# The first loads in another order, batch 1 prepared inside the first unit, and the first stacks copied from the part tiles

## The edit

The prologue prepares batch 0 alone. The small constants that fold the query weights are loaded ahead of the mask and the context, and ScalarE issues none of its loads until the context has landed. The stacks of the first four heads of batch 0 are copied on chip from the part tiles, 24 transfers of 16 partitions, issued by SyncE, GpSimd and ScalarE; the other heads go by way of DRAM as before. The loads of batch 1 come last in the prologue, its preparation starts at step 0 of the first unit, that of batch 2 goes from step 5 to step 8, and `load_consts` from step 2 to step 4.

```diff
--- before.py
+++ after.py
@@ -225,7 +225,8 @@
         pa_pool, pa_dve, pa_dve2 = sem("pa_pool"), sem("pa_dve"), sem("pa_dve2")
         key_done, bias_row_done = sem("key_done"), sem("bias_row_done")
         ka_spilled, bias_spilled, qa_spilled = sem("ka_spilled"), sem("bias_spilled"), sem("qa_spilled")
-        late_stacked = sem("late_stacked")
+        first_stacked, late_stacked = sem("first_stacked"), sem("late_stacked")
+        first_keys_in = sem("first_keys_in")
         keep_done, keys_masked, key_rounded, key_res_done = (sem("keep_done"), sem("keys_masked"), sem("key_rounded"),
                                                              sem("key_res_done"))
         pa_stats, pa_rstd, pa_norm = sem("pa_stats"), sem("pa_rstd"), sem("pa_norm")
@@ -281,11 +282,11 @@
 
             weights = [(n // 2 * 4 + n % 2 + 1, "weights", n) for n in range(E * NC // 2)]
             run(-1, beside((0, "fold_queries", 0), (0, "load_x", 0), (0, "load_context", 0), (0, "prep_a", 0),
-                           (3, "load_x", 1), (5, "load_context", 1), (5, "stack_a", 0), (0, "load_va", 0),
-                           (8, "spread_va", 0), (8, "prep_a", 1), (9, "fold_rest", 0)))
-            run(0, beside((2, "load_consts", 0), (13, "gates", 0), (0, "load_x", 2), (3, "load_context", 2),
-                          (5, "prep_a", 2), (4, "stack_a", 1), (9, "load_va", 1), (12, "load_x", 3),
-                          (14, "load_context", 3), (15, "empty_rows", 0)))
+                           (5, "stack_a", 0), (5, "load_va", 0), (8, "spread_va", 0),
+                           (4, "first_keys", 0), (9, "first_queries", 0), (9, "fold_rest", 0), (9, "load_x", 1), (9, "load_context", 1)))
+            run(0, beside((4, "load_consts", 0), (13, "gates", 0), (0, "prep_a", 1), (4, "load_x", 2),
+                          (7, "load_context", 2), (8, "prep_a", 2), (STACK_AT, "stack_a", 1), (9, "load_va", 1),
+                          (12, "load_x", 3), (14, "load_context", 3), (15, "empty_rows", 0)))
             run(1, beside((0, "prep_a", 3), (9, "load_va", 2), (0, "spread_va", 1), (STACK_AT, "stack_a", 2), (10, "end_a", 0)))
             run(2, beside((9, "load_va", 3), (0, "spread_va", 2), (0, "prep_b", 0), (STACK_AT, "stack_a", 3), (10, "end_a", 1)))
             run(3, beside((0, "spread_va", 3), (0, "prep_b", 1), (STACK_AT, "stack_b", 0), (10, "end_a", 2)))
@@ -333,6 +334,13 @@
             if value > 0:
                 eng.wait_ge(s, value)
 
+        def stack_first(eng, stack_t, parts, runs, low, done):
+
+            for slot, part, count, step in runs:
+                for n in range(count):
+                    eng.dma_start(stack_t[HD * (slot + n):HD * (slot + n + 1), NC * low:NC * (low + 1), :],
+                                  parts[low::P // HD, part + n * step, :, :]).then_inc(done, 16)
+
         class Chain:
 
             def __init__(self, eng, s, per):
@@ -358,11 +366,11 @@
             def load_context(b):
                 wait(sp, bias_row_done, b)
                 wait(sp, key_done, b)
-                sp.dma_start(mask_i, a["mask"][b].partition_broadcast(P)).then_inc(mask_in, 16)
-                sp.dma_start(ctx_t[:], a["ctx_t"][b]).then_inc(ctx_t_in, 16)
                 if b == 0:
                     for dst, name in first_consts:
                         sp.dma_start(dst, a[name]).then_inc(first_in, 16)
+                sp.dma_start(mask_i, a["mask"][b].partition_broadcast(P)).then_inc(mask_in, 16)
+                sp.dma_start(ctx_t[:], a["ctx_t"][b]).then_inc(ctx_t_in, 16)
 
             def spill(slots, parts, runs, done):
                 for slot, part, count, step in runs:
@@ -372,11 +380,17 @@
 
             def prep_a_keys(b):
                 wait(sp, key_done, b + 1)
+                if b == 0:
+
+                    stack_first(sp, stacks(0)[1], key_parts, K_PARTS, 0, first_stacked)
                 spill(ka_d[b], key_parts, K_PARTS, ka_spilled)
 
             def prep_a_queries(b):
                 wait(sp, bias_row_done, b + 1)
                 sp.dma_start(bias_d[b].unsqueeze(0), mask_bias[:]).then_inc(bias_spilled, 16)
+                if b == 0:
+                    wait(sp, qa2, NC)
+                    stack_first(sp, stacks(0)[0], q_parts, Q_PARTS, 0, first_stacked)
                 for c in range(NC):
                     wait(sp, qa2, b * NC + c + 1)
                     spill(qa_d[b, :, :, c:c + 1, :], q_parts[:, :, c:c + 1, :], Q_PARTS, qa_spilled)
@@ -393,7 +407,8 @@
                 else:
 
                     wait(sp, exp_done, (b - 1) * TILES)
-                stack(k_stack, ka_d[b], FIRST_HEADS if b == 0 else H, a_stacked)
+                if b:
+                    stack(k_stack, ka_d[b], H, a_stacked)
 
             def stack_a_queries(b):
                 q_stack, k_stack = stacks(b)
@@ -403,7 +418,6 @@
                 wait(sp, qa_spilled, (b + 1) * NC * COPIES)
                 if b == 0:
 
-                    stack(q_stack, qa_d[b], FIRST_HEADS, a_stacked)
                     stack(k_stack, ka_d[b], H - FIRST_HEADS, late_stacked, FIRST_HEADS)
                     stack(q_stack, qa_d[b], H - FIRST_HEADS, late_stacked, FIRST_HEADS)
                 else:
@@ -543,6 +557,10 @@
                 wait(pool, bias_spilled, b * 16)
                 nc.gpsimd.tensor_scalar(mask_bias[:], keep[0:1, :], 1.0, -MASKED, ALU.subtract,
                                         ALU.mult).then_inc(bias_row_done, 1)
+
+            def first_keys(b):
+                wait(pool, key_done, 1)
+                stack_first(pool, stacks(0)[1], key_parts, K_PARTS, 1, first_keys_in)
 
             def prep_a_thirds(b):
                 if b == 0:
@@ -655,7 +673,7 @@
                         f(piece)
 
             schedule(run, {
-                "gates": {0: gates}, "prep_a": {0: prep_a, 7: prep_a_thirds},
+                "gates": {0: gates}, "first_keys": {0: first_keys}, "prep_a": {0: prep_a, 7: prep_a_thirds},
                 "spread_va": {0: spread_va(0), 1: spread_va(1), 3: spread_va(2), 7: spread_va(3)},
                 "end_a": {-2: end_a_bias, 0: end_a},
                 "prep_b": {1: rope_sum(0), 3: rope_sum(1), 5: b_thirds(0), 6: rope_sum(2), 7: b_thirds(1),
@@ -664,6 +682,7 @@
 
         @block.scalar
         def _(act):
+            act.wait_ge(ctx_t_in, 16)
             for dst, name in fold_consts:
                 act.dma_start(dst, a[name]).then_inc(fold_in, 16)
             for t, name in constant_rows:
@@ -691,6 +710,9 @@
                 def f(b):
                     if i == 0:
                         wait(act, ka_spilled, b * COPIES)
+                        if b == 1:
+                            wait(act, first_keys_in, PARTS * 16)
+                            wait(act, first_stacked, 3 * PARTS * 16)
                     wait(act, (keys_masked, key_res_done)[i], b + 1)
                     nc.scalar.activation(key_parts[:, i, :, :], (ctx_t, key_res)[i][:], ACT.Copy).then_inc(key_rounded, 1)
                 return f
@@ -711,6 +733,10 @@
                     wait(act, qa_res, b * NC + c + 1)
                     nc.scalar.activation(q_parts[:, 1, c, :], q_res[:, c, :], ACT.Copy).then_inc(qa1, 1)
                 return f
+
+            def first_queries(b):
+                wait(act, qa2, NC)
+                stack_first(act, stacks(0)[0], q_parts, Q_PARTS, 1, first_stacked)
 
             def b_part0(i):
                 def f(b):
@@ -770,7 +796,7 @@
                     f(piece)
 
             schedule(run, {
-                "gates": {0: gates}, "load_consts": {0: load_consts},
+                "gates": {0: gates}, "load_consts": {0: load_consts}, "first_queries": {0: first_queries},
                 "prep_a": {1: key_part(0), 3: transposed(pa_t_ps, pa_t, norm_t, None, 0), 
                            3.25: key_part_1(False), 4: transposed(pa_t_ps, pa_t, norm_t, None, 1), 2.75: key_part_1(True),
                            5: qa_part0(0), 6: lambda b: (qa_part0(1)(b), qa_part1(0)(b)), 7: qa_part1(1)},
@@ -1183,7 +1209,10 @@
                             b = c - B
                             wait(pe, b_stacked[b % 2], (b // 2 + 1) * STACKED + 16 * (b % 2 == 0))
                         else:
-                            wait(pe, a_stacked, (c + 1) * (STACKED + 16))
+                            if c == 0:
+                                wait(pe, first_stacked, 3 * PARTS * 16)
+                                wait(pe, first_keys_in, PARTS * 16)
+                            wait(pe, a_stacked, c * STACKED + (c + 1) * 16)
                     for i in range(GH):
                         if is_unit(c) and j < QUADS:
```

## The program it belongs to

```python
def _L0_xattn_ref(values, keys, query, mask, Wv, Wk, Wq, Wo, bo):
    v = jnp.einsum('nshd,ed->nshe', v, Wv)
    k = jnp.einsum('nshd,ed->nshe', k, Wk)
    q = jnp.einsum('nshd,ed->nshe', q, Wq)
    energy = jnp.einsum('nqhd,nkhd->nhqk', q, k)
    energy = jnp.where(mask == 0, jnp.asarray(-1e+20, energy.dtype), energy)
    attn = jax.nn.softmax(energy / jnp.sqrt(jnp.asarray(E, energy.dtype)), axis=-1)
    out = jnp.einsum('nhql,nlhd->nqhd', attn, v).reshape(N, S, H * D)
    return out @ Wo.T + bo
...
x = x + jnp.tanh(g_xattn[0]) * _L0_xattn_ref(ctx_1024, ctx_1024, _layernorm(x, axis=-1), mask, Wv, Wk, Wq, Wo, bo)
x = x + jnp.tanh(g_ffn[0]) * _L0_ffn_ref(_layernorm(x, axis=-1), ...)
```

## Baseline

| | us |
|---|---|
| median of three runs | 849.62 (848.93 to 852.78) |
| profiled execution | 852.12, span 850.3 |
| PE busy | 704.2 (83%) |
| DVE busy | 520.0 (61%) |
| ACT busy | 397.0 (47%) |
| POOL busy | 274.7 (32%) |
| DMA of q1 (SyncE's and others' queue), share of 16 engines | 26.1% |

### Profiler output for the unedited kernel

The page is one execution under the profiler, slowest core; times in us unless marked ns, Lnnn a source line. Parts: engine busy times, 40 slices in busy tenths (PEclk is TensorE's granted clock), DMA queues, the critical chain, the costliest instruction groups (busy, mean ns, idle before and its releaser), DMA issues. The chain is left out here.

```text
span 850.3 us, 13946 instructions
## 1 busy us (share of the span) xinstructions
PE 704.2 (83%) x4696; PEld 420.0 (49%) x4697; DVE 520.0 (61%) x1174; ACT 397.0 (47%) x708; POOL 274.7 (32%) x362
## 2 busy tenths in 40 slices
PE   0376989789989989979988888874199999999992
PEld 0221322323322323544544444533199999999992
DVE  2456887589889987778777775734623333333330
ACT  1223767356656656645555454530334444444430
POOL 3333344122322412312221201201435555555542
PEclk9756999999999999999999998975589999999997
DMA  8699336611820620623845613421013322223321
GB/s 146 217 313 262 129 117 170 180 50 32 241 71 3 182 79 2 181 82 110 234 144 169 169 57 125 153 72 50 13 34 51 50 45 49 47 47 50 50 38 19
DMA packets 48287, 89.91 MB, mean 106 GB/s; under 512 B 9208, under 2 KB 33788, under 8 KB 47072
## 3 DMA queue, kind: packets, MB, share of 16 engines
q1 hardware_dynamic: 34346, 63.66, 26.1%
q0 software_dynamic: 10944, 22.97, 12.6%
q10 hardware_dynamic: 2948, 2.66, 1.2%
HBM read 54.86 MB, written 34.15 MB: 105 GB/s over the span
## 5 line engine op out<-in xcount | busy, mean ns | idle before, releaser
L760 ACT ACTIVATE probs<-score_k 128x512 f32<-128x512 f32 (+3 forms) x512 | 248.0, 515 | 219.4 <-PE score_k L1209 109.9
L1026 DVE TENSOR_REDUCE neg_max<-score_q 128x1 f32<-128x512 f32 (+3 forms) x512 | 280.4, 580 | 91.7 <-PE score_q L1197 50.1
L1209 PE MATMUL score_k<-w 99*128 99x512 bf16 (+3 forms) x384 | 140.2, 365 | 18.6 <-DMA w<-max_rows 15.2
L1193 PE MATMUL score_q<-w 97*128 97x512 bf16 (+3 forms) x384 | 145.0, 380 | 12.4 <-DVE neg_max L1026 12.3
L1437 PE MATMUL up<-h_t,up_weights 128*128 128x128 f32 x1248 | 148.3, 278 | 0.0
L1437 PEld LDWEIGHTS up<-h_t,up_weights 128*128 128x128 f32 x1248 | 145.2, 195 | 0.1
L1193 PEld LDWEIGHTS score_q<-w 97*128 97x128 bf16 x384 | 38.6, 101 | 111.1 <-DVE neg_max L1026 75.5
L1556 DVE TENSOR_TENSOR g_t<-up,silu 128x512 f32<-128x512 f32 x39 | 27.0, 692 | 103.0 <-ACT silu L1474 103.0
L1468 ACT ACTIVATE up_weights<-w 128x2048 f32 x39 | 74.4, 1911 | 14.7 <-issue 10.1
L1381 POOL DMA_INDIRECT out<-y,rows_o x39 | 62.6, 1604 | 49.8 <-DVE y L1562 48.9
L1474 ACT ACTIVATE silu<-up 128x512 f32<-128x512 f32 x39 | 23.3, 597 | 112.7 <-PE up L1437 112.7
(11 more groups left out here) (188 smaller groups left out, 798.2 us busy)
## 6 DMA issues: line engine op xcount, KB each, us to landing
w<-in_w POOLq DMA_DIRECT2D x24, 512.0 KB, 5.1
w<-ka_d SPq DMA_DIRECT2D x3, 1536.0 KB, 12.3
w<-qa_d SPq DMA_DIRECT2D x3, 1536.0 KB, 11.9
x<-in_x SPq DMA_DIRECT2D x8, 512.0 KB, 7.1
ka_d<-w SPq DMA_DIRECT2D x4, 768.0 KB, 3.6
qa_d<-w SPq DMA_DIRECT2D x8, 384.0 KB, 5.8
qb_d<-w SPq DMA_DIRECT2D x8, 384.0 KB, 3.3
w<-qb_d SPq DMA_DIRECT2D x2, 1536.0 KB
```

The lines of the kernel that those rows point to most:

```text
L760: nc.scalar.activation(probs[:, e % PT_QUADS, i, q0:S], score_k[n % SK_BUFS][:, q0:S], ACT.Exp, scale=SCALE[is_b(cc)]).then_inc(exp_done, 1)
L1026: nc.vector.tensor_reduce(neg_max[:, g, h * NT + i:h * NT + i + 1], score_q[n % SQ_BUFS][:, 0:width], AX.X, ALU.max, negate=True).then_inc ...
L1193: ins = nc.tensor.matmul(score_q[n % SQ_BUFS][:, 0:width], stacks(c)[0][0:ROWS_MAX, j, i * P:(i + 1) * P], stacks(c)[1][0:ROWS_MAX, kv(c, ...
L1209: ins = nc.tensor.matmul(score_k[n % SK_BUFS][:, q0:S], stacks(cc)[1][0:ROWS_EXP, kv(cc, h), kt * P:(kt + 1) * P], stacks(cc)[0][0:ROWS_EX ...
```

## Measured

Change in run time: +2.0%.

The changed kernel took 867.62 us (863.81 to 868.67, four runs) against 849.27 us for the kernel before in the same comparison: 18.35 us more, ratio 1.0199 with a 95% interval of 1.0157 to 1.0241. The prediction was 856 us with a range to 863 us: slower was right, the size was missed. The profiled execution took 868.2 us, 16.1 us over the 852.12 us of before.

What follows compares the result with a forecast made beforehand. The prediction took a serial start to bound the kernel where the change acts, with TensorE and VectorE nearly full afterwards. Its terms, -9.5 + 9 + 4 + 3 = +6.5 us, gave 856 us, range 845 to 863 us.

Steps and rivals of the forecast that it cites:

- An earlier start of the scores: End of the prologue: early folding weights and batch 1 moved out give a first score at 43 us, 9.5 us earlier.
- A wait of 9 us by VectorE for x of batch 1: First unit: x, issued behind the late stacks, lands near 56 us; VectorE is there near 47 us, a 9 us stall.
- The constants ahead of ScalarE's copy: First unit, step 4: constant issues of 10.7 us delay the copy TensorE's projection needs; 4 us beyond an earlier 6.7 us wait.
- Batch 1's work on VectorE in the unit: First unit: preparation of batch 1 takes turns on VectorE, an estimated 3 us not hidden by the stalls.
- The step that failed: From the first scores on, units keep TensorE and VectorE nearly full, so a first-unit shift counts as an end shift.
- The strongest way to the other side: First unit: x of batch 1 lands by the time VectorE asks, the 9 us stall vanishes, and the kernel takes 847 us.

## Looking back

### Why the direction was right and the size was not

The forecast was 856 us, 6.5 us over the kernel before. The cause of the 18.35 us that were measured (849.27 to 867.62) is two waits in the first unit, each behind something that stands ahead of it in an in-order queue, together with a third stretch that takes up 8.7 of the 13.0 us by which the scores start earlier. With the loads of batch 1 issued before the late stacks (those of the other twelve heads of batch 0) the kernel took 858.66 us, 9.0 us less than the changed one; with the constants issued at step 0 instead of step 4 it took 858.24 us, 9.4 us less; with both 849.48 us, the time of before (ratio 1.0003, 0.9982 to 1.0024). The direct copies and the other order of the first loads are not the cause: with them kept, and batch 1, batch 2 and the constants back on their old steps, the kernel took 850.91 us (ratio 1.0022, 1.0 to 1.0044).

The times below are those of the first unit. A head group is four of its sixteen heads; its maxima are taken by VectorE, copied by ScalarE and written as rows into the stacks, and TensorE's transposed scores of the group wait for these rows.

- **An earlier start of the scores, forecast as 9.5 us: 13.0 us.** They started at 39.51 us instead of 52.51. The mechanism was right (folding weights at 5.97 us instead of 22.44, batch 1 out of the prologue), the size too small. The early weights alone do not do it: with batch 1 back in the prologue the first scores came at 53.89 us. Batch 1 out of the prologue without them was not tried.
- **A wait of 9 us by VectorE for x of batch 1: 8.83 us.** The load of x was issued behind two stacks of 1152 KB and took 12.8 us to land; issued ahead of them, it left no wait. The Trainium skill, page "Perfetto Trace Analysis", section "Tensor Engine Instruction (MATMUL, LD_WEIGHTS)", calls VectorE's queue strictly first in, first out; the trace agrees: three tiles were scored and waiting for their maxima while VectorE stood.
- **The constants ahead of ScalarE's copy, forecast as 4 us net: 5.1 us net.** The forecast was the 10.7 us of ScalarE's DMA issues less a wait of 6.7 us for rows of maxima at nearly the same place before. TensorE waited 10.07 us for the copy. From the first maxima to the first transposed scores the changed kernel took 80.85 - 65.81 = 15.0 us, the kernel before 74.87 - 64.91 = 10.0 us, with its own wait of 6.75 us for the rows of maxima in it. In the changed kernel that wait would not have come back: with the constants at step 0 the first transposed scores started without any wait. That is why the move gave 9.4 us and not 4.
- **Batch 1's work on VectorE in the unit, forecast as 3 us: 5.1 us.** The first maxima came 13.9 us later after the start than before (26.3 instead of 12.4 us); 8.8 us of that is the wait for x. The 5.1 us left are a remainder, and VectorE was busy on batch 1 for as long in that stretch. With x early it was busy on it for 3.3 us, so about 2 us came with the late x: one normalisation took 2.2 instead of 0.4 us, while GpSimd worked on the keys of batch 1.
- **Where the prediction failed: its sum ended here.** At the first transposed scores the traces stand 6.0 us apart (-13.0 + 8.8 + 5.1 + 5.1), and the forecast of the whole was 6.5 us. That the two are so close is in part luck: the start came 3.5 us earlier than forecast, and two of the costs were 3.2 us larger. The step that failed was that from the start of the unit on TensorE and VectorE stay nearly full, so that a shift there is a shift of the end and nothing more would be lost. By the fourth group's maxima the distance was 14.6 us. Of the 8.7 us between, 6.2 us came from the second to the third group (22.3 instead of 16.1 us), 2.1 us from the third to the fourth, and 0.4 us before. In the stretch from the second to the third group TensorE was busy for 15.3 us in either kernel, 95% of it before and 69% in the changed one. There batch 1's spills meet batch 2's loads and preparation, which the change moved to step 8: TensorE stood 5.4 us for rows of maxima that SyncE issued behind a spill and a load. With batch 1, batch 2 and the constants back on their old steps the stretch took 16.2 us.
- **No single wait makes that stretch.** With those rows issued by GpSimd alone the kernel took 865.23 us (ratio 1.0182, within the interval of the changed kernel), and TensorE waited 7.14 us for ScalarE, which stood for batch 2's keys. With the two large waits away the same stretch took 26.1 us and consumed 9.9 us of a head start of 13.8 us, and another 2.1 us went from the third to the fourth group. With the rows by GpSimd and batch 2's context two steps earlier as well, it took 21.8 us and the kernel 846.16 us (ratio 0.9959, 0.9935 to 0.9983). In the remaining 5.7 us over the kernel before stands a wait of 4.8 us for the rows, at a DMA share of 0.96; that the full DMA engines make it is likely and not shown. How the stretch would split between the two batches if batch 2 left the unit altogether was not tried.
- **The shift did go through to the end.** The traces are 14.6 us apart at the last maxima of the first unit and 14.7 us at those of the eighth. Another 1.4 us between the profiled executions comes later, and its cause stays open.

The strongest way to the other side was forecast as a load of x that lands in time, with 847 us for the kernel. With that load early it took 858.66 us: the wait went, and the wait behind the constants (9.93 us) and the one for the second group's rows (5.26 us) stayed.

### What to carry to other kernels

Work taken out of a serial prologue enters the in-order queues of the stage that follows: for each moved piece ask what it waits for, and what stands behind it on that engine. A load that the moved work needs goes ahead of bulk transfers not needed yet, and a run of DMA issues goes where its engine would stand anyway, as the constants at step 0 did. Carry the sum on to the point where the two kernels run alike again: here that was some ten of the unit's steps past the last wait that had been priced.

### What the runs showed of the hardware that was not expected

The wait of TensorE for the second group's rows of maxima cost more than its length, because TensorE came back at the lower clock. The table by stretch of the changed kernel around it (us, busy time of PE, PEld, DVE, ACT and POOL, granted clock, DMA share, GB/s):

```profile
90.00:94.50 4.50, 4.46 (x26) 1.27 (x22) 3.99 (x9) 3.11 (x8) 1.16 (x1) 1.00 0.93 309
94.50:100.10 5.60, 0.29 (x2) 0.00 (x0) 2.76 (x9) 0.76 (x2) 1.88 (x1) 0.78 0.89 271
100.10:104.10 4.00, 3.93 (x13) 0.77 (x14) 0.71 (x2) 2.25 (x3) 3.75 (x5) 0.50 0.93 221
104.10:108.00 3.90, 3.90 (x19) 0.93 (x17) 3.90 (x9) 2.56 (x5) 2.20 (x2) 0.96 0.62 174
```

The granted clock is 1.00 before the wait, 0.50 (1.2 GHz) in the 4.0 us after it, in which TensorE was busy for 3.93 us, and 0.96 after that. A score matmul took 0.63 us at the lower level and 0.38 us at the full one. Not every wait did this at once: with the two waits away and the rows issued by GpSimd, the first two score matmuls after a wait of 3.53 us took 0.39 and 0.38 us, the third 0.56 us and the fourth 0.61 us.

A normalisation on VectorE took five times as long beside an operation of GpSimd. In the changed kernel it started while GpSimd was at the keys of batch 1 (`key_res`):

```profile
59.33 2.11 POOL L549 TENSOR_TENSOR key_res<-ctx_t,w 128x1024 f32<-128x1024 f32 x1
59.38 2.54 DVE L852 TENSOR_SCALAR norm<-x,mv,sc 128x256 f32<-128x256 f32 x2 [0.16 <-POOL sc L544]
```

The first of the two normalisations took 2.2 us and the others of the batch 0.40 us. The kernel before shows the same in its prologue: one of 2.2 us from 40.19 us on, beside GpSimd's `key_res` from 40.12 us on. With the loads of batch 1 early GpSimd was through at 51.12 us, the normalisations started at 51.64 us, and all four took 0.41 us. What the two engines share the traces do not show.

A small load took very long in the kernel before. The last 64 KB of the folding weights were issued at 3.70 us and TensorE went on at 22.44 us; in the changed kernel they were issued at 2.12 us and TensorE went on at 5.97 us. The order of the loads and the later issue of ScalarE's loads changed together here, and no run told them apart.
